# Moving the gate arithmetic of a gated cross-attention and mixture-of-experts block between engines and forward in program order

## The chip, the cores and the metric

The kernel runs on the 8 cores of one Trainium2 chip, each core with its own 4 of the 32 sequences and no traffic between cores. The metric is device microseconds of the slowest core, the median over several executions. A core has five engines that run their own instruction streams and meet at semaphores: TensorE (PE, matrix products), VectorE (DVE), ScalarE (ACT), GpSimd (POOL) and SyncE (SP, which issues transfers).

## The reference

Each core computes, for its 4 sequences of 128 tokens with 128 features:

```python
x = x + tanh(g_xattn) * attention(layernorm(x), ctx, ctx, mask)      # 16 heads of 8
h = layernorm(x) @ Wm + bm                                           # (tokens, 128)
t = h.reshape(tokens * 8, 16)                                        # 8 sub-tokens of a token
w = softmax(t @ expert_emb)                                          # over 16 experts
topw, topi = top_k(w, 2)
hmid = gelu(einsum('td,edi->tei', t, W1) + b1)                       # every expert, 64 hidden
eo = einsum('tei,eio->teo', hmid, W2) + b2
comb = (eo at topi, times topw, summed over the two)
x = x + tanh(g_ffn) * (comb.reshape(tokens, 128) @ Wo + bo)
```

## The kernel before

The 4 sequences are two halves of 2 (256 tokens), called half 0 and half 1. Attention takes about the first 47 us of the span. The rest, with which this document deals, is the expert block.

**Experts.** All 16 experts are computed for all sub-tokens. The work is cut into 32 units, n = 0 to 31 (16 for each half): a unit's first product, first_product(n), is two matmuls that write 1024 columns of PSUM (line 1123), and ScalarE applies Gelu to them in one instruction (line 876), which writes a slot of hid. Two PSUM buffers alternate, so the first product n waits for the Gelu of n-2. Two units make an output: second_product(k), k = 0 to 15, is eight matmul records (line 1140) that read hid and write output k, 128x512, into one of two PSUM banks, y_bank. PE's order is a loop over n, written out by hand: the first product n, whatever behind(n) lists for that n, and after every odd n the second product (n-2)//2, rounded down.

**Gates.** For each half the gates come from the logits: copy to SBUF (lg), maximum (best1), difference (lg_sh), first choice (tie1, top1, hot1), logits without it (lg2), second choice (best2, tie2, top2, hot2). In parallel the softmax: exponentials (ex; for half 0 by Exp, for half 1 by a tanh and a quotient, so that ScalarE's function table need not change again), their sum (gden), its inverse (grcp) and the shares (share). The share is split into three bf16 parts (share_parts on GpSimd), picked is the sum of the two choices, and gate_picked multiplies the parts by picked on VectorE. Then PE transposes the gates (gates_turn, line 1069), VectorE copies them out of PSUM (gates_copy, line 596), and 16 products repeat_gates(k) (line 1088) spread the gates of output k over the 128 partitions, into one of two PSUM banks.

**Meeting of outputs and gates.** The first HELD = 9 outputs are finished before their gates: they are copied with their bias to SBUF (held), by VectorE (biased, line 601) or, for outputs 1 and 3, by ScalarE (line 880), and later multiplied by the repeated gate straight out of PSUM (gated_held, line 607). For outputs 9 to 15 the repeated gate is copied to SBUF, by VectorE (rep_copy, line 613) or for the odd k by ScalarE (line 884), and then multiplied with the output in PSUM (gated, line 625). Second product k waits until output k-2 has been read; repeat_gates(k) until the gate k-2 has been read. The two products of a pair of outputs are added by GpSimd (add_sides, line 380), summed over the experts by PE (line 1156), and multiplied with the last weights.

**The second half's input.** x2_turn(1) (line 908) transposes the normalised residual of half 1, h_proj(1) makes h, and ScalarE writes h and its first bf16 part. VectorE makes the two other parts (h_parts, low). SyncE stores the parts and loads the stacked input h_stk of half 1, which the first product 16 waits for.

The order on VectorE is a list written by hand that interleaves gate steps with biased and gated_held. No scheduler changes anything: each engine runs its list and waits at semaphores.

## Time and profile before

| what | value |
|---|---|
| median of 3 executions | 107.8 us (107.74 to 107.83) |
| profiled execution, its own time | 107.12 us |
| its span, slowest core (core 7) | 105.6 us |
| spans of the 8 cores | 103.6 to 105.6 us |
| busy in the span | PE 85.8, DVE 63.7, ACT 60.6, POOL 46.8 us |

The span runs from the first to the last instruction of a core; the time of the execution is 1.5 us longer. A row of the trace gives start and length in us, the engine, the line, the operation, output and inputs, and in brackets how long the engine stood idle just before and on what. The granted clock is the share of TensorE's 2.4 GHz that was granted in a stretch (1.00 is 2.4 GHz, 0.50 is 1.2 GHz).

### The profile page before, as it was taken

Reading aid. Unit: us, or ns where it says so; the run is one execution under the profiler, and the core shown is the slowest. Engines: PE = TensorE matmul, PEld = TensorE weight load, DVE = VectorE, ACT = ScalarE, POOL = GpSimd, SP = SyncE. Lnnn points to the kernel's source line nnn. Section 1 sums busy time; section 2 is a strip of 40 time slices with the busy share of each in tenths; the row PEclk is TensorE's granted clock in tenths of the full one; section 3 lists DMA queues with packets and bytes.
Section 4 is the critical chain, followed back from the end, with each engine's and each line's share of the span. In section 5 each row is a group of like instructions: output and inputs, shape, how many; then the busy total and the mean of one; then the engine's idle time right before and its main releaser. Section 6 shows DMA issues by size and latency. Waiting matters only on the chain.

```text
span 105.6 us, 2292 instructions; the slowest of 8 cores (103.6 to 105.6 us)
## 1 busy us (share of the span) xinstructions
PE 85.8 (81%) x710; PEld 35.8 (34%) x710; DVE 63.7 (60%) x132; ACT 60.6 (57%) x87; POOL 46.8 (44%) x60
## 2 busy tenths in 40 slices
PE   3998769989988789495799898989970793999890
PEld 1244342233664434372123222322310431323370
DVE  1145759599754851738667566999992225275351
ACT  4231989671902404838839999685763047598510
POOL 6631999998690110000400784004266891343000
PEclk9999999999999999999769999999999589999999
DMA  2999960000000000233000223100000000000003
GB/s 10 241 172 274 317 235 0 3 6 0 12 6 0 0 3 6 75 84 103 0 6 0 72 77 104 48 0 6 0 0 0 0 0 0 0 3 6 0 0 99
DMA packets 4801, 5.20 MB, mean 49 GB/s; under 512 B 326, under 2 KB 4022, under 8 KB 4662
## 3 DMA queue, kind: packets, MB, share of 16 engines
q1 hardware_dynamic: 4646, 4.85, 17.5%
q10 hardware_dynamic: 144, 0.21, 0.5%
q8 instruction: 6, 0.10, 0.4%
q14 instruction: 5, 0.04, 0.1%
HBM read 3.98 MB, written 1.05 MB: 48 GB/s over the span
## 4 chain that ended last, share of the span: by engine, by line
PE 52%; issue 12%; ACT 12%; DVE 12%; POOL 4%; DMA 4%; DVEq 1%; ACTq 0%; POOLq 0%
PE psum L1140 11%; PE psum L1123 10%; PE psum L1008 7%; ACT hid L876 5%; DMA sb_a<-pack_a 4%; PE psum L933 3%; PE psum L989 3%; PE psum L1088 3%; PE psum L1187 2%; DVE rden L482 2%; DVE ex L567 2%; PE psum L1069 2%; PE psum L954 1%; DVE w_rep L625 1%; PE psum L920 1%
## 5 line engine op out<-in xcount | busy, mean ns | idle before, releaser
L876 ACT ACTIVATE hid<-psum 128x1024 f32<-128x1024 f32 x32 | 31.9, 1031 | 14.0 <-PE psum L1123 14.0
L1123 PE MATMUL psum<-h_stk,w_stk 128*128 128x512 bf16 x64 | 20.0, 400 | 1.5 <-ACT hid L876 1.3
L1140 PE MATMUL psum<-hid,sb_e 128*32 128x512 f32 x128 | 18.2, 641 | 2.2 <-DVE w_rep L625 2.2
L776 ACT ACTIVATE prob<-psum 128x1024 f32<-128x1024 f32 x8 | 7.9, 1023 | 9.6 <-PE psum L999 9.6
L446 DVE TENSOR_REDUCE m_sb<-psum 128x4 f32<-128x512 f32 x16 | 10.6, 684 | 2.7 <-PE psum L954 2.7
L380 POOL TENSOR_TENSOR w_rep<-w_rep 128x512 f32<-128x512 f32 x7 | 8.8, 1272 | 7.8 <-DVE w_rep L625 7.0
L292 POOL TENSOR_SCALAR ve<-mv 128x2 f32<-128x2 f32 x4 | 0.9, 234 | 22.8 <-DVE mv L503 18.4
L1123 PEld LDWEIGHTS psum<-h_stk,w_stk 128*128 128x128 bf16 x64 | 4.7, 99 | 16.9 <-issue 16.5
L625 DVE SCALAR_TENSOR_TENSOR w_rep<-psum,sb_a,w_rep 128x512 f32<-128x512 f32 (+1 forms) x8 | 5.4, 682 | 8.3 <-ACT w_rep L884 4.7
L482 DVE RECIPROCAL rden<-psum 128x128 f32<-128x128 f32 x4 | 3.8, 958 | 6.6 <-PE psum L1008 6.6
L305 POOL TENSOR_SCALAR q_diag<-q_full,sb_a 128x256 f32<-128x256 f32 x8 | 7.3, 924 | 0.1
L1088 PE MATMUL psum<-gT,repb 128*128 128x256 bf16 x32 | 6.3, 279 | 1.0 <-DVE w_rep L607 0.9
L601 DVE TENSOR_SCALAR prob<-psum,sb_a 128x512 f32<-128x512 f32 x6 | 4.5, 747 | 4.1 <-PE psum L1140 4.1
L954 PE MATMUL psum<-k_diag,q_quads 128*128 128x512 bf16 x16 | 6.1, 378 | 0.4 <-ACT q_quads L797 0.4
L933 PE MATMUL psum<-mask_qb,identb 128*128 128x512 bf16 x16 | 5.9, 381 | 0.2 <-DVE m_sb L446 0.2
L607 DVE TENSOR_TENSOR w_rep<-psum,prob 128x512 f32<-128x512 f32 x8 | 5.3, 664 | 0.0
L1008 PE MATMUL psum<-prob,v_blk 128*32 128x128 f32 x128 | 4.3, 275 | 1.2 <-ACT prob L776 0.7
L1140 PEld LDWEIGHTS psum<-hid,sb_e 128*32 128x32 f32 x128 | 2.7, 112 | 7.6 <-issue 7.5
L1088 PEld LDWEIGHTS psum<-gT,repb 128*128 128x128 bf16 x32 | 2.8, 98 | 6.3 <-issue 3.7
L1069 PE MATMUL psum<-identb,parts 128*128 128x128 bf16 x16 | 1.6, 262 | 3.6 <-DVE parts L592 3.6
L933 PE MATMUL psum<-mask_kb,identb 128*128 128x512 bf16 x16 | 4.3, 378 | 0.4 <-ACT prob L776 0.3
L989 PE MATMUL psum<-q_diag,k_full 32*128 32x512 f32 x32 | 4.6, 640 | 0.0
(138 smaller groups left out, 147.9 us busy)
## 6 DMA issues: line engine op xcount, KB each, us to landing
sb_e<-pack_e SPq DMA_DIRECT2D x1, 1032.0 KB, 11.7
w_raw<-w SPq DMA_DIRECT2D x1, 512.0 KB, 9.3
sb_d<-pack_d SPq DMA_DIRECT2D x1, 384.0 KB, 7.9
h_scr<-h_part SPq DMA_DIRECT2D x2, 192.0 KB, 2.0
h_stk<-h_scr SPq DMA_DIRECT2D x1, 384.0 KB, 3.7
h_stk<-h_scr SPq DMA_DIRECT2D x1, 288.0 KB, 2.9
mask_qi<-mask_q SPq DMA_DIRECT2D x1, 256.0 KB, 5.0
sb_c<-pack_c SPq DMA_DIRECT2D x1, 256.0 KB, 6.5
```

The costliest lines, as they stand in the source:

```text
L305: nc.gpsimd.tensor_scalar(q_diag[:, g * SEQ:(g + 1) * SEQ, j, :], q_full[:, g, :].rearrange("p (b n) -> p b n", n=S), col(C_HEAD + j), Non ...
L380: nc.gpsimd.tensor_tensor(z[:, g, 0, f, :], z[:, g, 0, f, :], z[:, g, 1, f, :], ALU.add).then_inc(z_sum, 1)
L446: nc.vector.reduce_max(m_sb[:, b, i, 0:IN_QUAD], peak_bank[k % 2].rearrange("p (j n) -> p j n", n=S), AXX).then_inc(m_ready, 1)
L776: nc.scalar.activation(prob[:, b % PROB_BUFS, 2 * h:2 * h + 2, :].rearrange("p i n -> p (i n)"), psum[:, 2 * h:2 * h + 2, :].rearrange("p ...
L876: nc.scalar.activation(hid[:, n % HID_BUFS, :], psum[:, slot:slot + 2, :].rearrange("p k n -> p (k n)"), ACT.Gelu).then_inc(hid_sb, 1)
L933: mm(dst[:, :], identb[:, :], mask_tile[:, b, :].unsqueeze(1).broadcast_to([P, IN_QUAD, S]), start=True, stop=False, skip_group_check=True)
L954: mm(peak_bank[k % 2], q_quads[:, g, i, first:first + S], k_diag[:, b, :, :].rearrange("p j n -> p (j n)"), start=False, stop=True, skip_g ...
L989: mm(score_bank[i], k_full[rows, g, first:first + S], q_diag[rows, b, :, :].rearrange("p j n -> p (j n)"), start=False, stop=False, skip_g ...
L1008: last = mm(dst[c * 32:(c + 1) * 32, :], factor(c, j), prob[:, b % PROB_BUFS, c, j * S:(j + 1) * S], start=(j == 0), stop=(j == IN_QUAD - 1))
L1088: last = mm(rep_bank(k)[:, odd * N:(odd + 1) * N], repb[:, first:first + P], gT[:, g, pair, :], start=True, stop=True)
L1123: last = mm(bank[2 * (n % 2) + k], w1_stk[:, tile * P:(tile + 1) * P], h_stk[:, g, pair, :].rearrange("p f n -> p (f n)"), start=True, sto ...
L1140: last = mm(y_bank[k % 2][t * 32:(t + 1) * 32, :], at["w2"][:, tile * 32:(tile + 1) * 32], hid[:, slot, t % 2 * 2 * N:(t % 2 + 1) * 2 * N] ...
```

## The change

- HELD goes from 9 to 12: outputs 0 to 11 are copied to SBUF and multiplied by gated_held; outputs 12 to 15 have their gates copied, all by VectorE.
- ScalarE copies seven outputs instead of two (0, 4, 6, 8, 9, 10, 11, after the Gelus 3, 12, 15, 19, 21, 23, 25) and no gates.
- The chosen experts are multiplied in ahead of the shares: kept multiplies ex by picked into share, gate_shares multiplies that by grcp, and share_parts splits the result. gate_picked is gone, and gates_turn waits for the parts themselves. For half 0 both and kept are VectorE's, for half 1 GpSimd's.
- h_parts(1), three instructions, moves from VectorE to GpSimd; logits_shift(1) moves from GpSimd to VectorE.
- The second half's gate steps stand closely together in VectorE's list, from the logits copy on, and fewer held outputs between them.
- The copy of the first stacks (ahead_copy, 96x512) moves from ScalarE to VectorE; ScalarE runs a Gelu on one column right after the Exp of half 0, which brings the load of Gelu's table to that place.
- repeat_gates(k) for k = 0 to 7 stands at n = 15 to 22 (before 14 to 21), gates_turn(1) at n = 23 (before 22), repeat_gates(8 to 15) at n = 24 to 31 (before 23 to 30). tanh for half 1 stands ahead of Gelu 10 instead of 14.

```diff
@@ -55,12 +55,10 @@
 Y_LAG = 2
 
 
-HELD = 9
-REP_AT = {14: 0, 15: 1, 16: 2, 17: 3, 18: 4, 19: 5, 20: 6, 21: 7, 23: 8, 24: 9, 25: 10, 26: 11, 27: 12, 28: 13, 29: 14, 30: 15}
-GATES_AT = (13, 22)
-SCALAR_OUTPUTS = {5: 1, 9: 3}
-SCALAR_READS = [9, 11, 13, 15]
-VECTOR_READS = [k for k in range(OUTPUTS) if k not in SCALAR_READS]
+HELD = 12
+GATES_AT = (13, 23)
+REP_AT = {15 + k if k < FH else 16 + k: k for k in range(OUTPUTS)}
+SCALAR_OUTPUTS = {3: 0, 12: 4, 15: 6, 19: 8, 21: 9, 23: 10, 25: 11}
 GATE_PARTS, GATE_SLOTS = 3, 4
...
@@ -348,10 +342,14 @@
 
             ranks = at["rank"].unsqueeze(1).broadcast_to(TK)
 
-            def logits_shift(g):
-                t = gates[g]
-                pool.wait_ge(best_ready[0], g + 1)
-                nc.gpsimd.tensor_tensor(t["lg_sh"][:, :, :], t["lg"][:, :, :], spread(t["best1"]), ALU.subtract).then_inc(shift_ready, 1)
+            def h_parts(g):
+
+                pool.wait_ge(h_full, g + 1)
+                nc.gpsimd.tensor_tensor(h_left[:, g, :], hT[:, g, :], h_part[:, g, 0, :], ALU.subtract).then_inc(h_rest, 1)
...
@@ -383,7 +381,8 @@
 
                 t = gates[g]
                 pool.wait_ge(grcp_ready, g + 1)
-                nc.gpsimd.tensor_tensor(t["share"][:, :, :], t["ex"][:, :, :], spread(t["grcp"]), ALU.mult).then_inc(share_ready, 1)
+                pool.wait_ge(kept_ready, g + 1)
+                nc.gpsimd.tensor_tensor(t["share"][:, :, :], t["share"][:, :, :], spread(t["grcp"]), ALU.mult).then_inc(share_ready, 1)
 
             def share_parts(g):
...
@@ -403,20 +402,26 @@
                 pool.wait_ge(hot_ready[1], g + 1)
                 nc.gpsimd.tensor_tensor(t["picked"][:, :, :], t["hot1"][:, :, :], t["hot2"][:, :, :], ALU.add).then_inc(hots_ready, 1)
 
+            def kept(g):
+
+                t = gates[g]
+                pool.wait_ge(hots_ready, g + 1)
+                pool.wait_ge(ex_ready, g + 1)
+                nc.gpsimd.tensor_tensor(t["share"][:, :, :], t["ex"][:, :, :], t["picked"][:, :, :], ALU.mult).then_inc(kept_ready, 1)
+
             rstd(1, mv2, ve2, rs2, ln2_mv, ln2_ve, ln2_rs)
             gate_shares(0)
             share_parts(0)
-            both(0)
-            logits_shift(1)
+            h_parts(1)
             for g in range(HALVES):
                 pool.wait_ge(tb_ready, 2)
                 residual_bias(g, x2[:, g, :], x2[:, g, :], tbf, x2n_ready, x2b_ready)
             powers(1)
             second_ranks(1)
+            both(1)
+            kept(1)
             gate_shares(1)
             share_parts(1)
-            both(1)
-            pool.wait_ge(gate_ready, HALVES)
             for g in range(HALVES):
                 for pair in range(FH // 2 - g):
                     add_sides(g, pair)
...
@@ -582,14 +587,24 @@
                 nc.vector.reciprocal(gates[g]["grcp"][:, :], gates[g]["gden"][:, :]).then_inc(grcp_ready, 1)
 
 
-            def gate_picked(g):
-
-                t = gates[g]
-                dve.wait_ge(part_ready, 3 * (g + 1))
+            def both(g):
+
+                t = gates[g]
+                dve.wait_ge(hot_ready[1], g + 1)
+                nc.vector.tensor_tensor(t["picked"][:, :, :], t["hot1"][:, :, :], t["hot2"][:, :, :], ALU.add).then_inc(hots_ready, 1)
+
+            def kept(g):
+
+                t = gates[g]
                 dve.wait_ge(hots_ready, g + 1)
-                shares = t["parts"][:, :, 0:GATE_PARTS, :]
-                chosen_ones = t["picked"][:, :, :].unsqueeze(2).broadcast_to([P, SEQ * FH, GATE_PARTS, EXPERTS])
-                nc.vector.tensor_tensor(shares, shares, chosen_ones, ALU.mult).then_inc(gate_ready, 1)
+                dve.wait_ge(ex_ready, g + 1)
+                nc.vector.tensor_tensor(t["share"][:, :, :], t["ex"][:, :, :], t["picked"][:, :, :], ALU.mult).then_inc(kept_ready, 1)
+
+            def ahead_copy():
+
+                dve.wait_ge(ahead_ps, 1)
+                dve.wait_ge(h_zero, 1)
+                nc.vector.tensor_copy(h_stk[0:H_STACK, 0, 0:AHEAD, :].rearrange("p f n -> p (f n)"), mix_bank[0:H_STACK, 0:AHEAD * N]).then_inc(ahead_in, 1)
 
             def gates_copy(g):
...
@@ -686,65 +701,60 @@
             low(0, h_part, h_left, h_mid, h_low)
             peak_logit(0, 1)
             logits_shift(0)
+            best_ranks(0)
+            ahead_copy()
+            top_rank(0, 1)
             denominator(3)
             attended(3)
-
-            best_ranks(0)
-            top_rank(0, 1)
+            chosen(0, 1)
             residual(1)
             ln2_bn(1)
             ln2_mean(1)
-            chosen(0, 1)
             leave_out(0)
+            peak_logit(0, 2)
+            gate_sum(0)
+            second_ties(0)
             ln2(1)
-            biased(0)
-            peak_logit(0, 2)
-            second_ties(0)
             second_ranks(0)
+            gate_inverse(0)
             top_rank(0, 2)
-            gate_sum(0)
             chosen(0, 2)
-            gate_inverse(0)
+            both(0)
+            kept(0)
+            biased(1)
             biased(2)
-            h_parts(1)
-            low(1, h_part, h_left, h_mid, h_low)
             dve.wait_ge(lg_ps, 2)
             nc.vector.tensor_copy(gates[1]["lg"][:, :, :].rearrange("p a e -> p (a e)"), turn_bank[:, 0:N]).then_inc(lg_sb, 1)
             peak_logit(1, 1)
-            biased(4)
-            gate_picked(0)
+            logits_shift(1)
             best_ranks(1)
             top_rank(1, 1)
+            biased(3)
+            gate_root(1)
+            chosen(1, 1)
+            gate_over(1)
+            leave_out(1)
+            gate_rise(1)
             gates_copy(0)
-            chosen(1, 1)
+            peak_logit(1, 2)
             biased(5)
-            gate_root(1)
+            second_ties(1)
             gated_held(0)
-            gate_over(1)
             gated_held(1)
-            gate_rise(1)
-            biased(6)
+            top_rank(1, 2)
+            gate_sum(1)
+            chosen(1, 2)
             gated_held(2)
-            leave_out(1)
+            gate_inverse(1)
             gated_held(3)
-            peak_logit(1, 2)
-            gated_held(4)
-            second_ties(1)
             biased(7)
-            gate_sum(1)
-            gated_held(5)
-            gate_inverse(1)
-            gated_held(6)
-            top_rank(1, 2)
-            gated_held(7)
-            chosen(1, 2)
-            biased(8)
-            gate_picked(1)
+            for k in range(4, FH):
+                gated_held(k)
             gates_copy(1)
-            gated_held(8)
+            for k in range(FH, HELD):
+                gated_held(k)
             for k in range(HELD, OUTPUTS):
-                if k in VECTOR_READS:
-                    rep_copy(k)
+                rep_copy(k)
                 gated(k)
             finish(1, x2[:, 0, :], fin_bank[SEQ][:, 0:N])
             for b in range(SEQ):
...
@@ -851,11 +861,9 @@
             act.wait_ge(lg_ps, 1)
             nc.scalar.copy(gates[0]["lg"][:, :, :].rearrange("p a e -> p (a e)"), turn_bank[:, 0:N]).then_inc(lg_sb, 1)
 
-            act.wait_ge(ahead_ps, 1)
-            act.wait_ge(h_zero, 1)
-            nc.scalar.copy(h_stk[0:H_STACK, 0, 0:AHEAD, :].rearrange("p f n -> p (f n)"), mix_bank[0:H_STACK, 0:AHEAD * N]).then_inc(ahead_in, 1)
             act.wait_ge(shift_ready, 1)
             nc.scalar.activation(gates[0]["ex"][:, :, :], gates[0]["lg_sh"][:, :, :], ACT.Exp).then_inc(ex_ready, 1)
+            nc.scalar.activation(spare[:, :], warm[:, 0:1], ACT.Gelu)
 
             def behind(n):
@@ -864,7 +872,7 @@
                     nc.scalar.copy(x2T[:, 1, :], turn_bank[:, 0:N]).then_inc(x2T_sb, 1)
                 if n == 7:
                     h_split(1, turn_bank)
-                if n == 14:
+                if n == 10:
                     gates_tanh(1)
 
             for n in range(HALVES * UNITS):
@@ -878,10 +886,6 @@
                     k = SCALAR_OUTPUTS[n]
                     act.wait_ge(y_ps, k + 1)
                     nc.scalar.activation(held(k), y_bank[k % 2][:, :], ACT.Identity, bias=col(C_B2 + k % 2)).then_inc(y_copied, 1)
-                if REP_AT.get(n) in SCALAR_READS:
-                    k = REP_AT[n]
-                    act.wait_ge(rep_ps, k + 1)
-                    nc.scalar.copy(gate_rows(w_rep, k).rearrange("p f n -> p (f n)"), rep_bank(k)[:, :]).then_inc(rep_copied, 1)
 
             for g in range(HALVES):
                 act.wait_ge(comb_ps, g + 1)
@@ -1056,7 +1060,7 @@
                 last.then_inc(lg_ps, 1)
 
             def gates_turn(g):
-                pe.wait_ge(gate_ready, g + 1)
+                pe.wait_ge(part_ready, 3 * (g + 1))
                 if g == 0:
                     pe.wait_ge(ahead_in, 1)
```

How the instructions stand, at three places.

GpSimd, from the end of the bias sums to the second half's gates. Names: tie is tie2, picked the two choices, parts the three parts of the share, h_left and h_part the parts of h, ex the exponentials. Before:

```order
L334 TENSOR_TENSOR x<-x,tbf 128x256 x2
L361 TENSOR_TENSOR ex<-ex 128x256 x2
L370 TENSOR_TENSOR tie<-tie,sb_e 128x256
L386 TENSOR_TENSOR share<-ex,grcp 128x256
L392 CAST parts<-share 128x16x16
L394 TENSOR_TENSOR share_left<-share,parts 128x256
L396 CAST parts<-share_left 128x16x16
L398 TENSOR_TENSOR parts<-share_left,parts 128x16x16
L404 TENSOR_TENSOR picked<-hot 128x256
```

Now:

```order
L348 TENSOR_TENSOR h_left<-hT,h_part 128x256
L350 CAST h_part<-h_left 128x256
L352 TENSOR_TENSOR h_part<-h_left,h_part 128x256
L328 TENSOR_TENSOR x<-x,tbf 128x256 x2
L359 TENSOR_TENSOR ex<-ex 128x256 x2
L368 TENSOR_TENSOR tie<-tie,sb_e 128x256
L403 TENSOR_TENSOR picked<-hot 128x256
L410 TENSOR_TENSOR share<-ex,picked 128x256
L385 TENSOR_TENSOR share<-share,grcp 128x256
L391 CAST parts<-share 128x16x16
L393 TENSOR_TENSOR share_left<-share,parts 128x256
```

The three parts of h come ahead of the bias sums, picked moves from behind the parts to the front of the shares, and a product of ex and picked is new; two further instructions of the parts follow as before.

VectorE, from the copy of half 1's logits (lg) to the copy of half 0's transposed gates (gT). prob holds a held output, hot is hot1, top is top1. Before:

```order
L712 COPY lg<-psum 128x256
L514 TENSOR_REDUCE best<-lg 128x16
L601 TENSOR_SCALAR prob<-psum,sb_a 128x512
L592 TENSOR_TENSOR parts<-parts,picked 128x16x48
L525 SCALAR_TENSOR_TENSOR tie<-lg_sh,sb_e 128x256
L542 TENSOR_REDUCE top<-tie 128x16
L596 COPY gT<-psum 128x1024
L548 TENSOR_TENSOR hot<-tie,top 128x256
```

Now:

```order
L727 COPY lg<-psum 128x256
L519 TENSOR_REDUCE best<-lg 128x16
L524 TENSOR_TENSOR lg_sh<-lg,best 128x256
L530 SCALAR_TENSOR_TENSOR tie<-lg_sh,sb_e 128x256
L547 TENSOR_REDUCE top<-tie 128x16
L616 TENSOR_SCALAR prob<-psum,sb_a 128x512
L566 TENSOR_SCALAR ex<-th 128x256
L553 TENSOR_TENSOR hot<-tie,top 128x256
L572 RECIPROCAL ex<-ex 128x256
L559 SCALAR_TENSOR_TENSOR lg<-hot,lg 128x256
L578 SCALAR_TENSOR_TENSOR ex<-th,ex 128x256
L611 COPY gT<-psum 128x1024
```

The product with picked is gone, the difference lg_sh is new here, and the quotient and lg2 (row lg<-hot,lg) stand ahead of the copy of half 0's gates.

ScalarE, the last Gelus (hid) with what stands between them. Before:

```order
L876 ACTIVATE hid<-psum 128x1024 x11
L884 COPY w_rep<-psum 128x512
L876 ACTIVATE hid<-psum 128x1024 x2
L884 COPY w_rep<-psum 128x512
L876 ACTIVATE hid<-psum 128x1024 x2
```

Now:

```order
L884 ACTIVATE hid<-psum 128x1024 x4
L888 ACTIVATE v_blk<-psum,sb_a 128x512
L884 ACTIVATE hid<-psum 128x1024 x2
L888 ACTIVATE v_blk<-psum,sb_a 128x512
L884 ACTIVATE hid<-psum 128x1024 x2
L888 ACTIVATE v_blk<-psum,sb_a 128x512
L884 ACTIVATE hid<-psum 128x1024 x2
L888 ACTIVATE v_blk<-psum,sb_a 128x512
L884 ACTIVATE hid<-psum 128x1024 x6
```

Copies of gates (w_rep) after the Gelus 24, 26, 28 and 30 are replaced by copies of held outputs (v_blk) after the Gelus 19, 21, 23 and 25; nothing stands between the last six Gelus.

## Rows read from the trace of the kernel before

**Rows 1.** Timeline, PE of core 7: start, length, instruction, idle before and releaser.

```profile
67.23 0.60 PE L1123 MATMUL psum<-h_stk,w_stk 128*128 128x512 bf16 x2
...
78.22 0.60 PE L1123 MATMUL psum<-h_stk,w_stk 128*128 128x512 bf16 x2
...
82.28 1.01 PE L1069 MATMUL psum<-identb,parts 128*128 128x128 bf16 x8 [3.45 <-DVE parts L592]
...
89.28 1.07 PE L1140 MATMUL psum<-hid,sb_e 128*32 128x512 f32 x8 [1.79 <-DVE w_rep L625]
90.28 0.60 PE L1123 MATMUL psum<-h_stk,w_stk 128*128 128x512 bf16 x2
...
92.68 0.61 PE L1123 MATMUL psum<-h_stk,w_stk 128*128 128x512 bf16 x2
...
98.97 1.06 PE L1140 MATMUL psum<-hid,sb_e 128*32 128x512 f32 x8 [0.42 <-DVE w_rep L625]
```

**Rows 2.** Stretches of 4 us, core 7: busy time of the engines, granted clock, DMA.

```profile
52.00:56.00 4.00, 4.00 (x22) 0.99 (x22) 2.22 (x6) 2.08 (x4) 0.68 (x1) 0.67 0.02 4
...
80.00:84.00 4.00, 1.72 (x10) 0.99 (x10) 1.16 (x2) 0.00 (x1) 3.13 (x4) 0.74 0.00 0
```

**Rows 3.** Timeline, the end of half 1's gates, core 7.

```profile
77.06 0.62 POOL L386 TENSOR_TENSOR share<-ex,grcp 128x256 f32<-128x256 f32 x1 [1.02 <-DVE grcp L582]
...
81.36 0.56 DVE L592 TENSOR_TENSOR parts<-parts,picked 128x768 bf16<-128x768 bf16 x1 [1.99 <-POOL picked L404]
```

**Rows 4.** Spans and mean granted clock of two cores.

```profile
core 6: 105.1 us, clock 0.984
core 7: 105.6 us, clock 0.968
```

**Rows 5.** Timeline, the head of the expert block: core 6 (PE), then core 7 (ACT).

```profile
54.67 0.41 PE L908 MATMUL psum<-sb_b,xn 128*128 128x128 f32 x2 [0.33 <-DVE xn L436]
...
47.92 1.28 ACT L876 ACT_TABLE_LOAD   x1 [0.59 <-PE psum L1123]
```

**Rows 6.** Chain that ended last, core 7, one piece per instruction group: start, length.

```profile
91.10 0.43 PE psum L1123 x2
91.53 0.22 PE psum L1088 x2
91.75 0.99 PE psum L1140 x8
...
100.03 0.86 PE psum L1156 x16
```

**Rows 7.** Groups by line and form, 46 to 102 us: busy us, mean ns of one.

```profile
L607 DVE TENSOR_TENSOR w_rep<-psum,prob 128x512 f32<-128x512 f32 x8 | 5.3, 664 | 0.0
...
L548 DVE TENSOR_TENSOR hot<-tie,top 128x256 f32<-128x256 f32 x4 | 1.7, 416 | 0.0
...
L394 POOL TENSOR_TENSOR share_left<-share,parts 128x256 f32<-128x256 f32 x2 | 1.6, 777 | 0.3
...
L386 POOL TENSOR_TENSOR share<-ex,grcp 128x256 f32<-128x256 f32 x2 | 1.2, 620 | 6.3 <-DVE grcp L582 6.3
...
L396 POOL CAST parts<-share_left 128x256 bf16<-128x256 f32 x2 | 0.8, 416 | 0.3
```

**Rows 8.** Timeline, ScalarE of core 7 around output 3.

```profile
62.25 0.69 ACT L880 ACTIVATE prob<-psum,sb_a 128x512 f32<-128x512 f32 x1
...
62.83 3.88 ACT L876 ACTIVATE hid<-psum 128x1024 f32<-128x1024 f32 x4
```

**Rows 9.** Timeline (GpSimd, VectorE, SP's queue), then the list of transfers: KB, us to landing.

```profile
60.62 0.67 POOL L398 TENSOR_TENSOR parts<-share_left,parts 128x256 bf16<-128x256 f32 x1
...
60.72 0.84 DVE L470 TENSOR_TENSOR h_part<-h_left,h_part 128x256 bf16<-128x256 f32 x1
...
63.34 0.33 SPq L265 DMA_DIRECT2D h_stk<-h_scr  x1
...
h_stk<-h_scr SPq DMA_DIRECT2D x1, 384.0 KB, 3.7
```

16 lines of the change are left out of this document (9 added, 7 removed).

## The prediction

> **What bounds the kernel now.** I read the timeline of PE first, then what its long waits end on, then the stretches with their granted clock, and last the durations by line. In the expert block PE is the engine that should set the time: in the chain of waits the later first product of a pair takes 0.43 us, a repeat of gates 0.22, a second product 0.99 [rows 6]. Where nothing is late, two units with their second product and two repeats take 92.68 - 90.28 = 2.40 us [rows 1], so 0.54 is left for the first product that follows a second one. Against that pace PE loses time at few places. Before the transpose of half 1's gates it stands idle for 3.45 us, and at 89.28 it waits 1.79 us for VectorE's product of output 9, behind the gate copies [rows 1]. The first of these is the end of one serial chain: share starts on GpSimd at 77.06, the split and picked follow on the same engine, VectorE's product with picked waited 1.99 us for it and starts at 81.36, PE at 82.28 [rows 3]. After the idle time the clock is low: 0.74 over 80 to 84, a mean of stretches at 2.4 and at 1.2 GHz [rows 2]. Eight transposes took 1.01 us there [rows 1]. So each of these waits costs more than itself.
>
> A second place is the head. On core 7 the clock fell once more, to a mean of 0.67 over 52 to 56 [rows 2]; core 6, with the higher mean clock of 0.984 [rows 4], shows the same place without it, and there the transpose of the normalised residual of half 1 waits 0.33 us for VectorE [rows 5]. That input comes out of attention, the residual and the layer norm, none of which the change shortens.
>
> **The change, part by part.**
>
> *Table early.* The load of 1.28 us stands in front of the first Gelu, at 47.92 [rows 5]. Put behind the Exp it runs while PE is still in attention, and the first Gelus come up to 1.28 us earlier. PE then reaches the transpose of half 1's residual earlier, and waits there for VectorE longer: without the low clock it already waited [rows 5]. I count 0. Bounds: 0, and on core 7 up to 1.3 if its low clock goes too (a mean of 0.67 over 4 us is 2.6 us at 1.2 GHz, and half of that is lost). The copy of the first stacks on VectorE (a 128x512 instruction of VectorE took 0.66 [rows 7]) lies beside attention's last weight sums on PE. It delays the last attention steps by at most 0.1; I count 0.
>
> *GpSimd gets h's parts.* They are two subtractions of 0.78 and a cast of 0.42 [rows 7], 2.2 us with the gaps between them, queued behind half 0's shares. These now wait for VectorE's kept(0), which I place at about 56.0 by following VectorE's list. One product of 0.62, two casts and two subtractions [rows 7] with their gaps are 3.5 us, so h's parts end at about 61.9. Before, VectorE's last part ended at 60.72 + 0.84 = 61.56, the load of the stack was issued at 63.34 and landed 3.7 us later [rows 9]; now it lands at about 67.4. The first product 16 will come at about 68.2. Cover of about 0.8 us, cost 0. If GpSimd is later by more than that, every further tenth is paid by PE.
>
> Here the two engines meet: VectorE's last part of h took 0.84 [rows 9] where a VectorE instruction with two 128x256 inputs in SBUF takes 0.42 [rows 7]; it stood beside half 0's last subtraction on GpSimd, at 60.62 [rows 9]. With h's parts on GpSimd the same happens to VectorE's difference and first tie of half 1. I take 0.4 each, 0.8 in all; the list has about 1 us of room there, since VectorE next waits for the first repeated gates. The Trainium skill (SBUF — State Buffer, section "SBUF: two separate sides") says the second port pair is an exclusive lock, so that the loser blocks for the rest of the other's instruction. By that, two such meetings behind subtractions of 0.78 would cost up to 1.6 us and not 0.8, and some 0.6 of it would show; the 0.84 agrees in kind, and fits a part of such a block as well.
>
> *ScalarE's seven outputs.* A Gelu follows the other after 3.88/4 = 0.97 us, and a copied output adds 62.83 - 62.25 = 0.58 [rows 8]. Units with an output thus take 2 x 0.97 + 0.58 = 2.52 of ScalarE for PE's 2.40; four such pairs stand in a row (units 18 to 25), 0.5 us in all. The transpose of half 1's gates, about 0.55 us of PE in the same stretch, covers that. I count 0 there, and 0.3 for the one at n = 12, where no repeat stands beside it and first product 15 waits for Gelu 13.
>
> *Half 1's gates.* This decides. VectorE's list is tied to the repeats: behind gated_held(1), which waits for repeat 1, stand top, sum and hot. From the end of repeat 1: 0.2 to start, 0.66 for the product and three instructions of about 0.42 [rows 7], which overlap a little: 1.9. Then GpSimd alone: its six instructions from share to picked took 81.36 - 77.06 = 4.30 before, with the hand-over to VectorE [rows 3]. The same six now run in another order, with one more product of 0.62 [rows 7] and a gap of 0.13: 5.05. The hand-over from VectorE to GpSimd is another 0.15, that to PE longer by 0.25 (82.28 is 0.36 after the end of VectorE's 0.56 from 81.36). Together 7.35. PE in that time does four pairs less a first product, two repeats and a second product: 9.6 - 0.5 - 0.44 - 1.0 = 7.6. So the transpose finds its input just in time. I count 0.2 for it; bounds 0 and 1.0 (every one of these GpSimd instructions a quarter longer, as 0.78 is against 0.62, less the cover).
>
> *The sum*, from core 7's rows [rows 1]:
> - First product 14 to 22 took 78.22 - 67.23 = 10.99. Now 4 x 2.40, less one repeat (they start a unit later), plus the 0.3 above: 9.7, with 0.1 for waits, 9.8. Saved 1.2: VectorE's long quotient no longer stands between the first held products.
> - First product 22 to 26 took 90.28 - 78.22 = 12.06. Now two pairs, 4.80, less a repeat, plus 0.55 for the transposes at full clock and the 0.2: 5.3. Saved 6.7: the wait of 3.45, the low clock after it, the wait of 1.79 (outputs 9 to 11 are now in SBUF and need no gate copy) and the time between.
> - First product 26 to second product 15 took 98.97 - 90.28 = 8.69. Now 4.80 + 0.54 + 0.22 + 0.43 + 0.22 + 0.99 and 0.86 for the first sum over experts (the second sum, of as many matmuls, took that [rows 6]), 8.1. Saved 0.6, the 0.42 wait among it.
> - The tail behind second product 15 is unchanged: 0. Its cover is GpSimd's sums, which now end before it.
>
> Sum 8.5. Core 7 falls from 105.6 to 97.1 if its low clock at the head stays, core 6 from 105.1 to 96.6 [rows 4]; the slowest core is one of these, 96.6 to 97.1. The profiled execution took 107.12, 1.5 more than its span, and the median is 107.8, 0.7 above it. So 96.8 + 1.5 + 0.7 = 99.0 us.
>
> **The rivals.**
>
> *Half 1's chain is still late.* For: the cover is only 0.25 us, all of it hangs on GpSimd, and the product ex x picked is one more instruction in the chain. Against: no VectorE instruction with two SBUF inputs runs beside that part, so its durations should be the short ones. Each microsecond of wait is paid, and a wait like the one of 3.45 us would bring the low clock again (1 to 1.5 us, as the second products at 1.2 GHz are twice as long). With waits of 1 to 3 us: 100 to 103.
>
> *The stack of half 1 is late.* If kept(0) comes later than 56.0, h's parts and the load slide with it. With 0.5 to 1.5 us beyond the cover: 99.5 to 100.5.
>
> *ScalarE becomes the bound.* Each output waits for its second product, which may itself be late; if a pair then takes 2.7 in place of 2.40 for the seven outputs, 2.1 us: 101.
>
> *Slower.* The copy of an output on ScalarE stands in front of the next Gelu and waits for a second product. In the kernel before, one late hand-over of this sort between ScalarE, VectorE and PE cost 1.79 us [rows 1]. If each of the seven outputs cost as much, 7 x 1.79 = 12.5 us would be lost, and the sum would end 4 us slower, at 112. It decides from 8.5/7 = 1.2 us per output on. Against it: the second product for each of them is issued in the same unit and ends, in my following of the order, within 0.3 us of the Gelu in front of the copy.
>
> **How the numbers follow.** The likeliest is the sum: 99.0, its own range 98.0 to 100.0, chance 0.60. The chain still late, 0.18; the stack late, 0.08; ScalarE the bound, 0.10; slower, 0.03; gains and losses that cancel, 0.01. The range takes the likeliest with its lower bound (no wait and no low clock on any core: 97.6) and reaches through the smaller waits of the rivals to 102.0. A measurement of this kernel can tell about 0.2% from no change. Faster 0.96, same 0.01, slower 0.03.
>
> **What would show it.** PE's idle time before the transpose of half 1's gates is under 0.5 us and ends on GpSimd; the granted clock is 1.00 from 56 us to the end; pairs take 2.4 to 2.5 us from first product 16 on; second product 15 begins about 89 to 90 in the span; the table load stands before the first Gelu's input and the transpose of half 1's residual starts about where core 6 had it, with a longer wait on VectorE. I am wrong if first product 16 waits for its stack, if PE waits for a Gelu in most pairs with a copied output, or if GpSimd's part of half 1's chain takes more than 6 us.

## The result, and the profile after

The changed kernel takes 98.07 us in the median (97.8 to 98.11) against 107.81 us for the kernel before, run beside it, a ratio of 0.909 (0.907 to 0.911). The prediction was 99.0 us, with a range of 97.6 to 102.0. The profiled execution took 98.07 us, its span 96.5 us on core 3. On core 7 the span fell from 105.6 to 95.6 us, on core 6 from 105.1 to 94.6 [rows 4]; core 3 is now the slowest, as its last attention product of half 1 began at 50.87, 0.9 to 2.4 us later than on the others. It is late from the start: the first projection of the queries, behind the load of the inputs, begins at 11.49 there and at 9.35 on core 2, and the same 2.1 us lie between the two at 50.87 and 48.72. So this is not the change's doing, and the rows below are measured from fixed points in the program.

PE of core 3 at the places of [rows 1] (start, length, instruction, idle before): the transpose of the normalised residual, the first products 14, 16, 22, the transpose of half 1's gates (line 1073), the first products 26 and 28, the second product 15:

```profile
55.51 0.41 PE L912 MATMUL psum<-sb_b,xn 128*128 128x128 f32 x2 [1.45 <-DVE xn L441]
...
67.17 1.17 PE L1127 MATMUL psum<-h_stk,w_stk 128*128 128x512 bf16 x4
...
69.75 0.59 PE L1127 MATMUL psum<-h_stk,w_stk 128*128 128x512 bf16 x2 [0.17 <-DMA h_stk<-h_scr]
...
76.95 0.60 PE L1127 MATMUL psum<-h_stk,w_stk 128*128 128x512 bf16 x2
...
78.04 0.61 PE L1073 MATMUL psum<-identb,parts 128*128 128x128 bf16 x8
...
81.98 0.60 PE L1127 MATMUL psum<-h_stk,w_stk 128*128 128x512 bf16 x2
...
84.38 0.61 PE L1127 MATMUL psum<-h_stk,w_stk 128*128 128x512 bf16 x2
...
89.93 1.04 PE L1144 MATMUL psum<-hid,sb_e 128*32 128x512 f32 x8
```

The transpose of half 1's gates stands without an idle time where 3.45 us were; two units take 84.38 - 81.98 = 2.40 us, the undisturbed pace of before, and nothing waits from there to second product 15. The clock row of the same stretches (time, then busy us of PE, its weight loads, VectorE, ScalarE, GpSimd, then the granted clock, DMA share and GB/s) answers to [rows 2]:

```profile
52.00:56.00 4.00, 2.55 (x16) 0.67 (x15) 3.78 (x14) 3.43 (x4) 0.97 (x2) 1.00 0.00 0
...
76.00:80.00 4.00, 4.00 (x33) 1.50 (x33) 2.27 (x4) 3.89 (x6) 3.72 (x5) 1.00 0.00 0
80.00:84.00 4.00, 4.00 (x31) 1.50 (x29) 2.36 (x4) 4.00 (x6) 3.79 (x4) 1.00 0.00 0
```

The granted clock is the full 2.4 GHz in all three; PE is busy all through from 76 to 84, and in 52 to 56 it still has the wait of 1.45 us. Half 1's gates on the same core (answering to [rows 3]), first GpSimd:

```profile
72.56 0.72 POOL L403 TENSOR_TENSOR picked<-hot 128x256 bf16<-128x256 f32 x1 [2.42 <-DVE hot L553]
73.49 0.68 POOL L410 TENSOR_TENSOR share<-ex,picked 128x256 f32<-128x256 f32 x1 [0.20 <-POOL picked L403]
74.31 0.62 POOL L385 TENSOR_TENSOR share<-share,grcp 128x256 f32<-128x256 f32 x1
...
76.96 0.67 POOL L397 TENSOR_TENSOR parts<-share_left,parts 128x256 bf16<-128x256 f32 x1
77.58 1.27 POOL L378 TENSOR_TENSOR w_rep<-w_rep 128x512 f32<-128x512 f32 x1
```

GpSimd's part runs from 72.56 to 77.63, 5.07 us, and PE's transpose starts 0.41 us after its end.

To compare kernels whatever the end of attention, I use two distances within a core: from the start of the last attention product of half 1 (attn_out) to the start of second product 15, called **block** below, and its last part, from the transpose of half 1's gates to second product 15, called **end**. Both leave out how late attention ended on a core. The kernel before took 106.9 to 107.8 us beside the four groups of runs, so runs of different groups are compared by ratio or by block, and the times that the expectations name count from 98.1 us.

| us | before | after |
|---|---|---|
| block, 8 cores | 48.45 to 49.96 | 38.92 to 39.85 (six cores within 38.92 to 39.06) |
| end | 16.60 to 17.64 | 11.89 to 11.90 |
| idle before the transpose of half 1's gates | 3.45 to 3.47 | none |

### The profile page after: what moved, and what is told of

It is laid out like the page before. It is cut to its first block, busy times and chain, and to the rows that moved or that the text cites. A ratio compares the mean times of both kernels' runs of the same rounds, so it can differ in the third digit from the quotient of the medians.

```text
span 96.5 us, 2294 instructions; the slowest of 8 cores (94.1 to 96.5 us)
## 1 busy us (share of the span) xinstructions
PE 82.9 (86%) x710; PEld 36.4 (38%) x710; DVE 62.4 (65%) x130; ACT 61.1 (63%) x88; POOL 47.6 (49%) x62
## 4 chain that ended last, share of the span: by engine, by line
PE 51%; DVE 14%; DMA 11%; issue 9%; POOL 6%; ACT 4%; DVEq 1%; POOLq 0%; ACTq 0%; SPq 0%
PE psum L1144 9%; PE psum L1127 8%; PE psum L1012 5%; DMA sb_a<-pack_a 4%; PE psum L937 4%; PE psum L1191 4%; DMA h_stk<-h_scr 4%; PE psum L1092 3%; PE psum L993 3%; DVE rden L487 3%; DMA h_scr<-h_part 3%; PE psum L1160 2%; PE psum L958 2%; PE psum L1035 1%; PE psum L924 1%
## 5 line engine op out<-in xcount | busy, mean ns | idle before, releaser
L884 ACT ACTIVATE hid<-psum 128x1024 f32<-128x1024 f32 x32 | 31.3, 1024 | 3.1 <-PE psum L1127 2.9
L1127 PE MATMUL psum<-h_stk,w_stk 128*128 128x512 bf16 x64 | 18.8, 381 | 0.6 <-ACT hid L884 0.3
L1144 PE MATMUL psum<-hid,sb_e 128*32 128x512 f32 x128 | 17.0, 604 | 0.0
L616 DVE TENSOR_SCALAR prob<-psum,sb_a 128x512 f32<-128x512 f32 x5 | 3.7, 743 | 1.6 <-PE psum L1144 1.6
L900 PE MATMUL psum<-warm 128*128 128x512 bf16 x7 | 3.1, 625 | 1.6 <-DVE warm L649 1.6
L807 ACT ACTIVATE q_quads<-psum,sb_a 32x256 bf16<-32x256 f32 x8 | 3.7, 464 | 1.1 <-PE psum L924 1.0
L1012 PEld LDWEIGHTS psum<-prob,v_blk 128*32 128x32 f32 x128 | 3.3, 109 | 2.7 <-issue 2.7
```

The source lines that it names most:

```text
L884: nc.scalar.activation(hid[:, n % HID_BUFS, :], psum[:, slot:slot + 2, :].rearrange("p k n -> p (k n)"), ACT.Gelu).then_inc(hid_sb, 1)
L1012: last = mm(dst[c * 32:(c + 1) * 32, :], factor(c, j), prob[:, b % PROB_BUFS, c, j * S:(j + 1) * S], start=(j == 0), stop=(j == IN_QUAD - 1))
L1127: last = mm(bank[2 * (n % 2) + k], w1_stk[:, tile * P:(tile + 1) * P], h_stk[:, g, pair, :].rearrange("p f n -> p (f n)"), start=True, sto ...
L1144: last = mm(y_bank[k % 2][t * 32:(t + 1) * 32, :], at["w2"][:, tile * 32:(tile + 1) * 32], hid[:, slot, t % 2 * 2 * N:(t % 2 + 1) * 2 * N] ...
```

## The experiments

Theory P (pace): with half 1's chain in time, PE sets the pace at full clock; what matters is which single steps stand in that chain and in the queue of outputs. The rivals are named in each expectation. All edits are to the changed kernel; ratios are to the kernel before, with a 95% interval.

**Was the early table load worth anything?**

```diff
-            nc.scalar.activation(spare[:, :], warm[:, 0:1], ACT.Gelu)
```

> The changed kernel without the one-column Gelu behind the Exp: the table load stands in front of the first Gelu again. Theory pace (TensorE's order sets the time, and the head is bound by the layer norm of half 1): TensorE's wait of about 1.5 us for the normalised residual shrinks to 0.3 us and takes the load in; 0 to 0.4 us slower (98.1 to 98.5 us), more only where the clock falls at the head again. Rival table (the early load is a gain of its own): 1.28 us slower, 99.4 us.

Measured: 97.51 us, ratio 0.908 (0.900 to 0.916). The block is 39.0 to 39.2 us on seven cores, 0.1 longer. The load of 1.28 us is back in front of the first Gelu, and the wait of the transpose of half 1's residual shrinks from 1.44-1.60 us to 0.16-0.32 us on those seven: what the load gives, that wait takes. (The 0.1 us lie behind the transpose of half 1's gates: the end is 11.96 in place of 11.89.)

**What is it worth that GpSimd makes h's parts?**

```diff
@@ GpSimd
-            h_parts(1)
@@ VectorE, behind biased(2)
+            h_parts(1)
+            low(1, h_part, h_left, h_mid, h_low)
```

> The changed kernel with the three parts of h of half 1 back on VectorE, ahead of the copy of the logits, as before the change. Theory pace: the 1.5 us on VectorE lie in its wait for the repeated gates, and only tanh, which ScalarE has in front of Gelu 10, may be late; first product 16 no longer waits for its stack; 0.4 us faster to 0.8 us slower (97.7 to 98.9 us). Rival relief (the change gains by what it takes off VectorE): 1.5 us slower, 99.6 us.

Measured: 99.17 us, ratio 0.926 (0.920 to 0.933); block 40.8 us on six cores and 41.95 on two, 1.9 and more longer, all of it ahead of the transpose of half 1's gates (the end stays 11.89). This is outside the theory's range; the rival, by which the change gains by what it takes off VectorE, came nearer with 1.5. Core 0, PE, ScalarE and VectorE around the place:

```profile
63.69 0.59 PE L1128 MATMUL psum<-h_stk,w_stk 128*128 128x512 bf16 x2 [1.43 <-ACT hid L885]
...
62.22 0.42 ACT L860 ACTIVATE th<-lg_sh 128x256 f32<-128x256 f32 x1 [1.74 <-DVE lg_sh L523]
...
59.96 0.78 DVE L474 TENSOR_TENSOR h_part<-h_left,h_part 128x256 bf16<-128x256 f32 x1
60.66 0.41 DVE L728 COPY lg<-psum 128x256 f32<-128x256 f32 x1
...
61.70 0.43 DVE L523 TENSOR_TENSOR lg_sh<-lg,best 128x256 f32<-128x256 f32 x1
```

VectorE's copy of half 1's logits waits behind h's parts (58.42 to 60.74), the difference lg_sh comes at 61.70, and tanh needs it. tanh now stands ahead of Gelu 10, so ScalarE waits 1.74 us with every later Gelu behind it, and PE waits for the Gelu. In the changed kernel tanh starts at 60.28 on this core, without a wait. The move of h's parts pays for the earlier tanh. (With tanh at its old place, ahead of Gelu 14, this was not run, so the 1.9 us are the price beside the early tanh.) PE waited 1.57 or 1.58 us there on three cores and 1.42 or 1.43 on five. On two of the three, those with 41.95, the granted clock fell behind the wait, to 0.68 and 0.69 over 64 to 68 us. A second product takes 1.94 us there, which fits the further 1.1 us.

**Are twelve held outputs needed, or would nine do?**

```diff
-HELD = 12
+HELD = 9
-SCALAR_OUTPUTS = {3: 0, 12: 4, 15: 6, 19: 8, 21: 9, 23: 10, 25: 11}
+SCALAR_OUTPUTS = {3: 0, 12: 4, 15: 6, 19: 8}
```

> The changed kernel with nine outputs held instead of twelve: the gates of outputs 9 to 11 are copied by VectorE and those outputs multiplied from PSUM; ScalarE copies outputs 0, 4, 6, 8. Theory pace: second product 11 is issued right behind repeat 9 and must wait for copy and product of output 9, about 2.0 us of idle time on TensorE; 1.8 to 3.0 us slower (99.9 to 101.1 us). Rival relief: VectorE has three products and three copies where it had three products, ScalarE three copies less; 0 to 0.5 us slower (98.1 to 98.6 us).

Measured: 100.38 us, ratio 0.937 (0.930 to 0.945); block 42.0 to 42.2 us on seven cores, end 15.03 in place of 11.89. The whole loss on these lies behind the transpose, at two second products (11 and 12; core 1):

```profile
80.79 1.07 PE L1144 MATMUL psum<-hid,sb_e 128*32 128x512 f32 x8 [1.83 <-DVE w_rep L640]
...
84.42 1.07 PE L1144 MATMUL psum<-hid,sb_e 128*32 128x512 f32 x8 [1.16 <-DVE w_rep L640]
```

This is the wait of 1.79 us of [rows 1] again: second products wait for VectorE's products of outputs two earlier. Twelve held outputs remove it, for 3.1 us (1.8 to 3.0 expected).

**Is it the order of half 1's gate steps, or the work moved between engines?** The same instructions on every engine; in VectorE's list the steps of half 1's gates are spread among the held outputs as before the change, and the copy of half 0's gates moves forward between them:

```diff
             biased(5)
-            second_ties(1)
+            gate_root(1)
             gated_held(0)
+            gate_over(1)
             gated_held(1)
-            top_rank(1, 2)
...
+            gated_held(6)
+            top_rank(1, 2)
+            gated_held(7)
+            chosen(1, 2)
```

> The changed kernel with half 1's gate steps on VectorE spread between the held products as in the kernel before; nothing else changed, no engine has more or less work. Theory pace: the second choice is known after gated_held(7), at about 79.0 in the span; GpSimd's part takes 5.2 us from there, so TensorE waits about 6.3 us before the transpose, and the clock falls after it (1.0 to 1.5 us more): 104.5 to 106.5 us. Rival relief: equal work, 98 to 99 us.

Measured: 105.88 us, ratio 0.985 (0.976 to 0.994), as expected; block 47.0 to 48.2 us, 8 to 9 longer. Core 0, PE:

```profile
81.96 1.01 PE L1075 MATMUL psum<-identb,parts 128*128 128x128 bf16 x8 [6.30 <-POOL parts L397]
82.90 1.93 PE L1146 MATMUL psum<-hid,sb_e 128*32 128x512 f32 x8
```

and the stretches of that core:

```profile
76.00:80.00 4.00, 0.00 (x0) 0.00 (x0) 0.42 (x2) 1.11 (x2) 2.81 (x5) 1.00 0.00 0
80.00:84.00 4.00, 2.04 (x16) 0.98 (x16) 0.69 (x1) 0.00 (x0) 3.72 (x5) 0.57 0.00 0
84.00:88.00 4.00, 4.00 (x20) 1.19 (x16) 1.01 (x2) 2.48 (x3) 2.50 (x3) 0.58 0.00 0
```

The wait is 6.30 or 6.31 us on every core, and behind it the granted clock is 0.57 and 0.58 on this core, mostly 1.2 GHz: the second product takes 1.93 us instead of 1.06, and the end is 13.6 to 14.65 us. With only the order undone, nearly the whole gain is gone. That the wait is longer than before (6.3 against 3.46) has one reason in the new arithmetic. The second choice, on core 7 before and on core 3 here:

```profile
78.30 0.41 DVE L548 TENSOR_TENSOR hot<-tie,top 128x256 f32<-128x256 f32 x1
...
76.10 0.42 DVE L553 TENSOR_TENSOR hot<-tie,top 128x256 f32<-128x256 f32 x1
```

From its end to the start of the transpose it takes 3.57 us before (78.71 to 82.28) and 5.54 here (76.52 to 82.06). There is one more product, and the shares, which before began at 77.06 [rows 3], 1.65 us ahead of the end of the choice, now wait for it. So multiplying the choice in ahead lengthens this part, and it pays only with an order in which the choice is ready early. The remaining 0.9 us of the longer wait were not taken apart.

**How much room does half 1's chain have?** Two needless additions on GpSimd between kept(1) and the second half's shares, on a buffer that nobody reads any more; the second run takes 1536 columns.

```diff
             kept(1)
+            spent = q_diag[:, :, :, :].rearrange("p b j n -> p (b j n)")[:, 0:512]
+            nc.gpsimd.tensor_tensor(spent, spent, spent, ALU.add)
             gate_shares(1)
```

> The changed kernel with one needless addition of 128x512 on GpSimd inside half 1's chain, between the product with the choices and the shares (about 1.28 us as the additions of the two sides, with its gap 1.4 us). It doubles values that nothing reads any more. Theory pace: TensorE reaches the transpose 0.4 us after the parts are ready, so 0.8 to 1.1 us of wait appear there, all paid: 98.9 to 99.3 us. Rival: the chain has more cover than that, or the wait is made up later: 98.1 to 98.4 us.

> The same with one needless addition of 128x1536 (3.2 to 3.8 us). Theory pace: 2.8 to 3.6 us of wait before the transpose; the granted clock falls after it as it did in the kernel before, which costs another 1.0 to 1.5 us: 101.8 to 103.2 us. Rival (the clock's part is not paid, because ScalarE and VectorE then set the pace): 2.8 to 3.6 us in all, 100.9 to 101.7 us.

Measured for 512 columns: 98.36 us, ratio 0.915 (0.907 to 0.922), block 39.6 to 39.8 us on six cores (+0.75); for 1536 columns: 100.28 us, ratio 0.939 (0.932 to 0.945), block 41.3 to 41.4 us on six cores (+2.4). Core 1 with 512 columns, GpSimd and PE:

```profile
73.00 0.68 POOL L410 TENSOR_TENSOR share<-ex,picked 128x256 f32<-128x256 f32 x1 [0.20 <-POOL picked L403]
73.64 1.04 POOL L424 TENSOR_TENSOR q_diag<-q_diag 128x512 f32<-128x512 f32 x1
74.64 0.62 POOL L385 TENSOR_TENSOR share<-share,grcp 128x256 f32<-128x256 f32 x1
...
77.28 0.67 POOL L397 TENSOR_TENSOR parts<-share_left,parts 128x256 bf16<-128x256 f32 x1
...
78.31 0.61 PE L1075 MATMUL psum<-identb,parts 128*128 128x128 bf16 x8 [0.59 <-DVE w_rep L624]
```

and with 1536 columns:

```profile
70.72 0.67 POOL L410 TENSOR_TENSOR share<-ex,picked 128x256 f32<-128x256 f32 x1 [0.20 <-POOL picked L403]
71.35 2.75 POOL L424 TENSOR_TENSOR q_diag<-q_diag 128x1536 f32<-128x1536 f32 x1
74.05 0.62 POOL L385 TENSOR_TENSOR share<-share,grcp 128x256 f32<-128x256 f32 x1
...
77.72 0.61 PE L1075 MATMUL psum<-identb,parts 128*128 128x128 bf16 x8 [2.29 <-POOL parts L397]
```

From kept to the next product is 0.82 us in the changed kernel (73.49 to 74.31); here it is 1.64 and 3.33. So the additions put 0.82 and 2.51 us into the chain, and the block grows by 0.75 and 2.4: the chain of the changed kernel has about 0.1 us of room. (With 512 columns the row of PE names VectorE as the releaser; the parts on GpSimd end at 77.95, 0.36 before the start, the same distance as with 1536 columns, so they are the one waited for.) The additions were shorter than the expectations took them to be (1.4 and 3.2 to 3.8 us), and so were the waits: 0.6 and 2.3 us. The median of 98.36 us therefore lies in the range of the rival, by which there is more cover, but the wait and the block contradict it. In one part theory P missed: after the wait of 2.3 us the clock stayed at 1.00 on seven of eight cores, and the end at 11.89 us. So the clock's part was not paid there, as the rival had it, but not for the rival's reason, as the clock did not fall at all. On core 6 alone it fell (0.71 over 80 to 84 us) and the end took 13.46 us; why on that core is not shown.

**Is multiplying the choice in ahead of the shares worth something for half 1?** VectorE multiplies half 1's parts by picked again, and kept(1) is gone:

```diff
@@ GpSimd
-            kept(1)
@@ VectorE
-            for k in range(4, FH):
+            for k in range(4, FH - 1):
                 gated_held(k)
+            gate_picked(1)
+            gated_held(FH - 1)
...
```

> The changed kernel with half 1's choices multiplied in last, on VectorE, as before the change: GpSimd has one product less (0.68 and a gap of 0.15), VectorE a product of 0.55 with hand-over of 0.25 behind the parts. Theory pace: the chain is as long as it was, TensorE's cover of 0.4 us stays or shrinks a little: 97.9 to 98.4 us. Rival (multiplying the choice in ahead is what shortened the chain): 0.6 to 1.5 us slower, 98.7 to 99.6 us.

Measured: 97.96 us, ratio 0.916 (0.910 to 0.922); block 39.55 us (+0.6), with a wait of 0.43 to 0.45 us on every core. Core 1, GpSimd, VectorE and PE:

```profile
74.05 4.05 POOL L378 TENSOR_TENSOR w_rep<-w_rep 128x512 f32<-128x512 f32 x3
...
74.26 1.47 DVE L616 TENSOR_TENSOR parts<-parts,picked 128x768 bf16<-128x768 bf16 x1
...
76.09 0.61 PE L1085 MATMUL psum<-identb,parts 128*128 128x128 bf16 x8 [0.43 <-DVE parts L616]
```

The median lies in the theory's range, but the block and the wait are what the rival forecast, at its lower bound (0.6 to 1.5 us slower). The theory took the chain to be about as long. From the start of picked to PE's transpose it takes 6.07 us here (70.02 to 76.09) and 5.41 to the moment PE could start in the changed kernel (70.67 to 76.08, core 1). It would be 0.25 shorter, but VectorE's product, 0.56 us in [rows 3], takes 1.47 beside GpSimd's next addition. In this run picked still stands ahead of the shares in GpSimd's list; shares ahead of the choice, as before the change, were not run with the new order.

**Are the outputs 8 to 11 better on ScalarE or on VectorE?**

```diff
-SCALAR_OUTPUTS = {3: 0, 12: 4, 15: 6, 19: 8, 21: 9, 23: 10, 25: 11}
+SCALAR_OUTPUTS = {3: 0, 12: 4, 15: 6}
@@ VectorE, between gated_held(4) and gated_held(11)
+            biased(8)
...
+            biased(11)
```

> The changed kernel with outputs 8 to 11 copied by VectorE instead of ScalarE (four times 0.75 us more on VectorE, four times 0.58 us less on ScalarE). Theory pace: VectorE stands idle for about 1.1 us in each of these pairs, ScalarE is no bound either; 97.9 to 98.4 us. Rival relief: VectorE's 3 us show at least by half, 99.6 us or more; rival ScalarE bound: 0.5 us faster or more.

Measured: 97.89 us, ratio 0.915 (0.909 to 0.920); block 39.04 us. No difference: either engine hides them.

**Can the remaining waits be had?** In the changed kernel PE waits 1.45 us at the transpose of half 1's residual, and on some cores for half 1's stack (0.17 us on core 3, 0.22 on core 4, and on core 5):

```profile
69.10 0.59 PE L1127 MATMUL psum<-h_stk,w_stk 128*128 128x512 bf16 x2 [0.95 <-DMA h_stk<-h_scr]
```

Three versions were run with the changed kernel itself. The first puts x2_turn(1) behind second product 1; the second lets GpSimd make h's parts inside half 0's split; the third does both.

```diff
@@ PE's loop
-                if n == 4:
-                    x2_turn(1)
...
+                if n == 5:
+                    x2_turn(1)
@@ GpSimd, inside share_parts
+                if g == 0:
+                    h_parts(1)
```

> The changed kernel as it is, beside the three that follow: 98.1 us.

> The changed kernel with the transpose of half 1's normalised residual behind second product 1 instead of in front of first product 5, so that TensorE works through the 1.45 us in which it waited for VectorE. Theory pace with the stack as the next bound: first products 5 to 15 come 0.5 to 1.4 us earlier, but the stack of half 1 hangs on GpSimd's parts of h behind half 0's shares and lands no earlier, so first product 16 waits that much longer: 0 to 0.3 us faster (97.8 to 98.1 us). Rival (only TensorE's idle time counts): 1.2 us faster, 96.9 us.

> The changed kernel with GpSimd's parts of h between the second and the third step of half 0's split instead of behind it. The stack lands about 1.2 us sooner. Theory: only the wait of first product 16 goes, which is 0 on most cores and 0.2 to 0.95 us on three of them, one of them the slowest: 0.1 to 0.6 us faster (97.5 to 98.0 us). Rival (no core that sets the time waits there): 98.1 us.

> Both of the last two edits together. Theory pace with the stack as the next bound: now the earlier head can be kept, 0.9 to 1.5 us faster (96.6 to 97.2 us), more than the sum of the two alone. Rival (ScalarE sets the pace from Gelu 5 to Gelu 13): 0.2 to 0.6 us faster, as the stack's edit alone.

| version | median us | ratio | block us | wait for the stack |
|---|---|---|---|---|
| changed | 97.36 | 0.905 (0.899 to 0.912) | 38.9 to 39.3 | 0.15, 0.30, 0.65 us on three cores |
| turn later | 97.09 | 0.903 (0.897 to 0.910) | 38.6 to 38.8, two cores 39.2 and 39.7 | 0.60 and 1.03 us on those two |
| h's parts sooner | 97.45 | 0.903 (0.895 to 0.910) | 38.8 to 39.0 | none |
| both | 97.03 | 0.902 (0.896 to 0.908) | 38.56 to 38.62 | none |

The version with both is the best one and the steadiest over the cores, but its gain over the changed kernel, 0.4 us in the trace, can't be told apart in the times. The theory expected 0.9 to 1.5 us; the rival's figure (0.2 to 0.6) was right. Of the single edits, the later transpose did what the theory said (0 to 0.3 us, with the waits for the stack longer), and the sooner parts of h did what their rival said: the waits for the stack go, and the time does not move. Core 0 of the version with both, PE:

```profile
54.41 0.67 PE L1052 MATMUL psum<-xT,sb_d 128*128 128x256 f32 x2 [0.18 <-ACT xT L873]
55.34 0.59 PE L1128 MATMUL psum<-h_stk,w_stk 128*128 128x512 bf16 x2 [0.26 <-ACT hid L885]
...
62.26 0.59 PE L1128 MATMUL psum<-h_stk,w_stk 128*128 128x512 bf16 x2 [0.27 <-ACT hid L885]
...
65.67 0.38 PE L1093 MATMUL psum<-gT,repb 128*128 128x256 bf16 x2 [0.27 <-DVE gT L612]
```

Part of what the removed wait gave came back in short waits that the changed kernel does not have: 0.18 us for ScalarE's copy of xT, 0.26 for a Gelu and 0.27 for VectorE's copy of half 0's gates (that of 0.27 at 62.26 was there already). So ScalarE is only one of those that pace PE here. Of the 1.2 us that the removed wait of 1.6 did not give, the remaining 0.5 are not accounted for.

## Why the prediction was right, and where it was not

**Half 1's chain** held, and closely. From the end of repeat 1 (70.57 on core 3) the parts end at 77.63 and PE could start 0.36 later, 7.42 us where 7.35 were worked out; PE got there after 7.47 us where 7.6 were. The pieces agree too (GpSimd 5.07 for 5.05, up to the end of hot 1.85 for 1.9). The 0.2 us of wait counted for it was not there, yet the cover is 0.1 us and not 0.25: the rival of a late chain missed by no more than that, and the additions show its price. (The terms of PE's way, 9.6 - 0.5 - 0.44 - 1.0, make 7.66 and not 7.6, so by the prediction's own figures the cover was 0.3.) A chain that is long enough by 0.1 us, forecast from terms that are good to about as much, came out on the right side partly by luck. The spread order shows what the change avoids.

**The sum** was 8.5 us and should have been larger. Between the points of [rows 1] first product 14 to 22 takes 9.78 us (9.8 predicted), 22 to 26 takes 5.03 (5.3), and 26 to second product 15 takes 7.95 (8.1): 8.98 us saved. Ahead of first product 14, counted at nothing, the transpose of the residual to first product 14 takes 11.67 us on core 0, where it took 12.05 before; with 0.1 from the last attention product to the transpose (4.79 after 4.90) that is 0.5 more. The terms mis-sized were the stretch from 22 to 26 (7.03 saved, not 6.7), the one after it (0.74, not 0.6) and the head (0.5, not 0). On core 7 the head gave 1.4 more, about the upper bound of 1.3 that the prediction named: the low clock of [rows 2] at 52 to 56 us is gone, but on that core it stands at 0.57 over 44 to 48 now, ahead of these points, so the span gained little by it.

**The total** was 0.9 us too high mostly for another step: the 0.7 us by which the earlier profiled execution lay under its median was added, and the new profiled execution took 98.07 us, which is the median. Its distance to the span was 1.57 us (1.5 counted). The slowest span was 96.5 us where 96.8 were worked out, since the larger saving was partly spent on core 3's late attention.

**The stack of half 1** is the step that failed, by a sign that the prediction itself named: first product 16 waits for its stack. "Cover of about 0.8 us, cost 0" was wrong on three cores of eight (0.17 to 0.95 us). That h's parts end at about 61.9 was near (60.7 to 62.5 on seven cores; 56.0, 3.5 and 2.2 make 61.7). The term that was off is the time from there to the load. Before, the load was issued 1.65 to 1.78 us after the last part on all eight cores [rows 9]; now it is 1.66 to 1.76 on three cores and 2.35 to 3.15 on five, among them the three that wait. On core 3 the parts end at 63.38 and the load is issued 2.6 us after:

```profile
66.00 0.33 SPq L259 DMA_DIRECT2D h_stk<-h_scr  x1
```

The load waits for the third store, which lands 2.5 us after its issue on core 3 and 1.5 on core 2. Why the stores land later on these cores is not shown. So the rival of a late stack happened in part, for less than 1 us and not by its cause, a late kept(0), which ended at 56.0 and 56.2 on cores 4 and 5 where 56.0 was counted; on core 3, which sets the time, it cost 0.17. With h's parts sooner the wait is gone on all cores.

**The tanh ahead of Gelu 10** stood in no step. It waits for VectorE's difference of half 1's logits, and the move of h's parts is what makes that early enough. The prediction asked only what h's parts cost GpSimd, not what their absence from VectorE was worth: 1.9 us beside the early tanh, the largest single price after the order and the held outputs.

**VectorE beside GpSimd.** The two meetings that the prediction counted, of VectorE's difference and first tie with h's parts, came on three cores of eight. Core 1, GpSimd, then VectorE:

```profile
60.09 0.40 POOL L350 CAST h_part<-h_left 128x256 bf16<-128x256 f32 x1
60.63 0.67 POOL L352 TENSOR_TENSOR h_part<-h_left,h_part 128x256 bf16<-128x256 f32 x1
...
60.24 0.53 DVE L524 TENSOR_TENSOR lg_sh<-lg,best 128x256 f32<-128x256 f32 x1
...
60.87 0.71 DVE L530 SCALAR_TENSOR_TENSOR tie<-lg_sh,sb_e 128x256 f32<-128x256 f32 x1
```

Alone each takes 0.42 us, so the two cost 0.4 in all, where 0.8 were counted. On the other five cores they took 0.42 and 0.43, and a later instruction met GpSimd's bias sums. Core 3:

```profile
63.34 1.47 POOL L328 TENSOR_TENSOR x<-x,tbf 128x256 f32<-128x256 f32 x2
...
64.14 0.95 DVE L553 TENSOR_TENSOR hot<-tie,top 128x256 f32<-128x256 f32 x1
```

It too takes 0.42 us alone, so this meeting cost 0.53. In the run with the late choice a meeting cost 1.47 - 0.56 = 0.91. The Trainium skill (SBUF — State Buffer, section "SBUF: two separate sides") has the loser of the shared port wait out the other's instruction. By that rule the instruction of core 3, in front of a second bias sum that ends near 64.81, would last 64.81 - 64.14 + 0.42 = 1.09 us, and that of the late choice, in front of an addition that ends near 74.05 + 4.05/3 = 75.40, 1.14 + 0.56 = 1.70 us; the two of core 1 would last 0.67 and 0.85. The measured 0.95, 1.47, 0.53 and 0.71 lie 0.14 to 0.23 below the rule each time, while a fixed 0.4 a meeting gives 0.82, 0.96, 0.82 and 0.82, 0.3 too much to 0.5 too little. What a meeting costs here follows from how much of the other's instruction is left, less 0.14 to 0.23 us.

**The other rivals.** ScalarE is not the bound: between its first pair of Gelus and its last it waits for PE 3.2 us in all on core 3, and four outputs moved off it change nothing. So the slower case fell too; no copied output cost a wait. The early table at 0 was right, and its load indeed moves its gain into the wait for VectorE.

Undone singly, the parts are worth, in us of the block: the order of half 1's steps 8 to 9, twelve held outputs 3.1, h's parts on GpSimd 1.9, the choice ahead 0.6, the table and ScalarE's last four outputs 0.1 each. They don't add up to the 9.7 us of the whole (medians of the eight cores): several parts remove the same idle time, and the order has its price with the choice multiplied in ahead. The 0.5 us at the head were not taken apart further.

## What to carry to other kernels

When two engines meet through a serial chain, follow the chain from its last external release to its consumer and compare that with the consumer's work in the same time; here both came out within 0.15 us, and the order in one list decided over nearly the whole gain. A step that is moved ahead in the chain can make that order matter more. When work leaves an engine, ask what else in that engine's list starts earlier and who waits for it, not only what the work costs where it goes. How far one profiled execution lies from its median (0.7 us below it before, on it after) is no term of a sum for another kernel.
